# Third attention layer: project queries and keys once, copy them into four row groups by DMA, and place the next batch's projections in the tail of the batch before

### Which function is being tuned?

```python
def _L3_attn_ref(x, W_attn, W_proj):
    N_HEAD = 4
    B, T, C = x.shape
    hs = C // N_HEAD
    qkv = x @ W_attn
    q, k, v = jnp.split(qkv, 3, axis=2)
    q, k, v = (to_heads(q), to_heads(k), to_heads(v))
    scale = 1.0 / np.sqrt(hs)
    att = jnp.einsum('bhqd,bhkd->bhqk', q, k) * scale
    att = jnp.where(causal, att, jnp.finfo(att.dtype).min)
    att = jax.nn.softmax(att, axis=-1)
    y = jnp.einsum('bhqk,bhkd->bhqd', att, v)
    y = y.transpose(0, 2, 1, 3).reshape(B, T, C)
    return y @ W_proj

t = t + _L3_attn_ref(_ln_t(t), L3_attn_W_attn, L3_attn_W_proj)
```

### What does the change do?

The weights lose their four repetitions: `w_qkv` holds the queries, keys and values of all four heads, 128 columns each. A unit projects all heads of queries, keys or values for 512 tokens, so a batch has 6. ScalarE takes the high part and VectorE the low part of each, once, to `f_once_q` and `f_once_k`, and SyncE copies them by DMA to the two row groups each in which they are wanted, in three pieces (256, 256 and 512 tokens); steps 0, 8 and 16 of the scores wait for the pieces. Four of the next batch's units stand behind the turned inverse of query block 6, two behind that of block 7, ahead of the output projection. The fourth pair of token tiles is turned at step 32 in place of behind block 6. The tokens' tile `f_xT` is no longer double. The load of the last weights is issued behind the copies of batch 0. In the last expert layer a ring of buffers that lived in the weights' place has two of its four in a tile of its own.

```diff
-    k.w_qk = Split(k, "w_qk", [P, 2, HEADS, P], ctx)
-    k.w_v = Split(k, "w_v", [P, C], ctx)
+    k.w_qkv = Split(k, "w_qkv", [P, 4, P], ctx)
...
-    UNITS = 18
+    UNITS = 6
...
-        xT = Split(k, "f_xT", [P, 2 * N], ctx)
-        qk = [[sb(f"f_{n}{h}", [P, N], F32R) for h in range(HEADS)] for n in "qk"]
+        xT = Split(k, "f_xT", [P, N], ctx)
+        once = [Split(k, "f_once_" + n, [P, N], ctx) for n in "qk"]
+        spread_to = [sb(f"f_{n}", [P, HEADS, N], F32R) for n in "qk"]
+        qk = [[t[:, h] for h in range(HEADS)] for t in spread_to]
...
-        units = [(2, 0, 0), (2, 0, 1)] + [(w, h, half) for half in range(2) for w in range(2) for h in range(HEADS)]
-        unit_banks = (0, 1, 2, 3, 6, 7)
+        units = [(1, 0), (0, 0), (1, 1), (0, 1), (2, 0), (2, 1)]
+        UNIT_BANKS = (1, 2, 3, 0, 1, 2)
+        unit_bank = lambda u: ps[:, UNIT_BANKS[u]]
+        PIECES = ((0, slice(0, 256)), (0, slice(256, 512)), (1, slice(512, 1024)))
+        TIMES_MOVED = 8
...
             def _(sp):
-                weights.load(sp)
+                def move(w, piece, part, low):
+                    for other in range(2):
+                        group = 2 * other + low if w == 0 else 2 * low + other
+                        cols = PIECES[piece][1]
+                        sp.dma_start(spread_to[w][32 * group:32 * group + 32, :, cols].bitcast(F32), part[:, cols].bitcast(F32)).then_inc(spread[piece], 16)
+
+                for b in range(B):
+                    if b:
+                        sp.wait_ge(s_ready, b * STEPS)
+                    for piece, (half, _) in enumerate(PIECES):
+                        for u, w in ((2 * half, 1), (2 * half + 1, 0)):
+                            sp.wait_ge(hi_taken, b * 4 + u + 1)
+                            move(w, piece, once[w].hi, 0)
+                        for u, w in ((2 * half, 1), (2 * half + 1, 0)):
+                            sp.wait_ge(proj_taken, b * UNITS + u + 1)
+                            move(w, piece, once[w].lo, 1)
+                    if b == 0:
+                        weights.load(sp)
...
+                def project(b, u):
+                    w, half = units[u]
+                    if u < 4:
+                        pe.wait_ge(x_high, (b + 1) * TWOS)
+                        pe.wait_ge(x_low, (b + 1) * TWOS)
+                        if b:
+                            pe.wait_ge(prob_ready, b * STEPS - (1 if UNIT_BANKS[u] < 2 else 0))
+                    else:
+                        pe.wait_ge(proj_taken, b * UNITS + u - 3)
+                    x = [part[:, half * 512:half * 512 + 512] for part in (xT.hi, xT.lo)]
+                    left = k.w_qkv.hi[:, w], k.w_qkv.lo[:, w]
+                    product(t, unit_bank(u), left, x).then_inc(proj_ready, 1)
+
+                for u in range(UNITS):
+                    project(0, u)
+
                 for b in range(B):
...
+                    pe.wait_ge(proj_taken, b * UNITS + UNITS)
+                    if b:
+                        pe.wait_ge(added, b * 2)
+                    for kb in range(QT):
+                        mm = t.transpose(TR[:, kb], vT[:, kb * P:kb * P + P], k.ident[:])
+                    mm.then_inc(v_ready, 1)
 
                     def scores(n):
...
-                        if n < 4:
-
-                            pe.wait_ge(proj_taken, b * UNITS + last_unit(n) + 1)
-                        elif n == 4:
-                            pe.wait_ge(proj_taken, b * UNITS + UNITS)
+                        if n in (0, 8, 16):
+                            pe.wait_ge(spread[n // 8], (b + 1) * 16 * TIMES_MOVED)
...
+                        if n == STEPS and b + 1 < B:
+                            pe.wait_ge(prob_ready, b * STEPS + STEPS - 1)
+                            turn_x(b + 1, 3)
...
                                 turn_inv(qi)
+                                if b + 1 < B and qi == QT - 2:
+                                    for u in range(4):
+                                        project(b + 1, u)
+                    if b + 1 < B:
+                        project(b + 1, 4)
+                        project(b + 1, 5)
                     pe.wait_ge(y_taken, b * QT + QT)
...
+                def take_low(b, u):
+                    w, half = units[u]
+                    hi, lo = once[w].hi[:, cols(half)].bitcast(F32), once[w].lo[:, cols(half)]
+                    dve.wait_ge(hi_taken, b * 4 + u + 1)
+                    if b:
+                        for piece in ((0, 1), (2,))[half]:
+                            dve.wait_ge(spread[piece], b * 16 * TIMES_MOVED)
+                    if w:
+                        v.tensor_tensor(lo, unit_bank(u), hi, ALU.subtract).then_inc(proj_taken, 1)
+                    else:
+                        v.scalar_tensor_tensor(lo, unit_bank(u), SCALE, hi, ALU.mult, ALU.subtract).then_inc(proj_taken, 1)
...
+                        if n == STEPS and b + 1 < B:
+                            low(b + 1, 3)
+                        if n == STEPS + 2 and b + 1 < B:
+                            for u in range(4):
+                                take_low(b + 1, u)
...
+                def take_high(b, u):
+                    w, half = units[u]
+                    act.wait_ge(proj_ready, b * UNITS + u + 1)
...
+                    s.activation(once[w].hi[:, cols(half)], unit_bank(u), ACT.Copy,
+                                 scale=1.0 if w else SCALE).then_inc(hi_taken, 1)
```

More of the change, by code:

```diff
@@ L120, in place_weights @@
                (k.w1, a["w1"]), (k.w3, a["w3"]),
-               (k.w_qk, a["w_qk"]), (k.w_v, a["w_v"])]
+               (k.w_qkv, a["w_qkv"])]
 def place_last_weights(k, ctx):
@@ L1620, in gelu_experts @@
         weighted = [sb(f"weighted{i}", [P, T]) for i in range(RING)]
-        w_hi = [flat2(part)[:, i * T:i * T + T] for part in (k.w_qk.hi, k.w_qk.lo) for i in range(RING // 2)]
+        w_hi = [flat2(k.w_qkv.hi), flat2(k.w_qkv.lo)] + [sb(f"weighted_hi{i}", [P, T], F32R)[:] for i in range(RING - 2)]
         w_lo = [sb(f"weighted_lo{i}", [P, T], F32R)[:] for i in range(RING)]
@@ L1869, in attention3 @@
         weights = Splitting(k, "f_weights", k.split_last, [k.y[:, i * E * H3:(i + 1) * E * H3] for i in range(2)])
-        of_x, of_hi = sb("f_of_x", [P, 2]), sb("f_of_hi", [P, 2])
-        names = ("consts", "proj_ready", "hi_taken", "proj_taken", "v_ready", "v_taken", "s_ready", "max_ready", "prob_ready",
+        names = ("proj_ready", "hi_taken", "proj_taken", "v_ready", "v_taken", "s_ready", "max_ready", "prob_ready",
                  "t_ready4", "t_ready5", "t_taken4", "t_taken5", "o_ready", "wide_ready", "i_ready", "i_taken", "y_taken",
@@ L1874, in attention3 @@
                  "x_turned", "x_high", "x_low")
-        (consts, proj_ready, hi_taken, proj_taken, v_ready, v_taken, s_ready, max_ready, prob_ready, t_ready4, t_ready5, t_taken4, t_taken5,
+        (proj_ready, hi_taken, proj_taken, v_ready, v_taken, s_ready, max_ready, prob_ready, t_ready4, t_ready5, t_taken4, t_taken5,
          o_ready, wide_ready, i_ready, i_taken, y_taken, z_ready, added, pair_weighed, pair_added, counted, agreed, rooted,
@@ L1878, in attention3 @@
         gathered = [k.sem(f"f_gathered{i}") for i in range(RING)]
+        spread = [k.sem(f"f_spread{i}") for i in range(3)]
         OUT, INV = [ps[:, 6 + i, 0:P] for i in range(2)], [ps[:, 6 + i, P:2 * P] for i in range(2)]
@@ L1920, in attention3 @@
         OUT_LAG = LAG + HEADS
-        units = [(2, 0, 0), (2, 0, 1)] + [(w, h, half) for half in range(2) for w in range(2) for h in range(HEADS)]
-        unit_banks = (0, 1, 2, 3, 6, 7)
-        unit_bank = lambda u: ps[:, unit_banks[u % len(unit_banks)]]
-        last_unit = lambda bank: max(u for u in range(UNITS) if unit_banks[u % len(unit_banks)] == bank)
-        TURN_V = 6
+        units = [(1, 0), (0, 0), (1, 1), (0, 1), (2, 0), (2, 1)]
[3 more added lines that the diff above has]
+        TIMES_MOVED = 8
         cols = lambda half: slice(half * 512, half * 512 + 512)
@@ L1931, in attention3, with x_place @@
         FIRST_QI = 3
-        COUNT_AT, ROOT_AT, INVERT_AT, NORM_AT = 9, 18, 18, 19
+        COUNT_AT, ROOT_AT, INVERT_AT = 9, 18, 18
+        NORM_AT = (19, 23, 27, 29)
         def turned_x(b, j):
-            return ps[:, j if b == 0 else 6 + (FIRST_QI + j) % 2, 256:512]
+            return ps[:, j, 256:512] if b == 0 else ps[:, 6 + (FIRST_QI + j) % 2, 256:512] if j < 3 else ps[:, 0, 256:512]
         def joins(b, qi):
[L1939 to L1943, removed]
+            return b + 1 < B and FIRST_QI <= qi < FIRST_QI + TWOS - 1
+        def x_place(part, j):
+            return part[:].rearrange("c (h w) -> c w h", w=W)[:, 8 * j:8 * j + 8]
         def gather(g, b, n):
@@ L1979, in _ @@
                     gather(g, 0, n)
[L1980 to L1984, removed]
                 for n in range(RING, 2 * M):
@@ L1987, in _ @@
                     gather(g, 0, n)
-                pool.wait_ge(consts, 16)
```

(58 more changed lines are left out.)

### What did one profiled run look like?

One profiled execution on the slowest core, in us unless ns is written; L12 is line 12 of the kernel. 1 busy time (PEld: TensorE's weight loads), 2 busy tenths in 40 slices (PEclk: granted clock), 3 DMA queues, 4 the chain that ended last, 5 costly groups with the idle time before them and its releaser, 6 DMA issues. The chain is left out here.

```text
span 1113.1 us, 21527 instructions
## 1 busy us (share of the span) xinstructions
PE 922.0 (83%) x7153; PEld 753.3 (68%) x7154; DVE 767.8 (69%) x1992; ACT 633.9 (57%) x1447; POOL 274.5 (25%) x357
## 2 busy tenths in 40 slices
PE   4599999785663799999538798989999659999998
PEld 4477888764643799999526575675766437778785
DVE  6465766786478644444349878878788647889997
ACT  0154444364460055555328668868687648888885
POOL 2176000100002654444279888000000000000000
PEclk7799999986875599999859899999999789999999
DMA  9333000000002022222211010000000025554430
GB/s 358 113 117 123 5 0 1 1 1 1 0 1 76 5 63 62 61 61 62 81 45 58 25 30 25 1 1 1 2 1 1 1 50 120 115 108 96 94 85 19
DMA packets 34661, 57.64 MB, mean 52 GB/s; under 512 B 5234, under 2 KB 19970, under 8 KB 33432
## 3 DMA queue, kind: packets, MB, share of 16 engines
q1 hardware_dynamic: 30232, 47.72, 15.8%
q0 software_dynamic: 4352, 8.92, 3.4%
HBM read 47.58 MB, written 9.04 MB: 51 GB/s over the span
## 5 line engine op out<-in xcount | busy, mean ns | idle before, releaser
L2063 PE MATMUL psum<-ident,f_prob 128*128 128x128 f32 x576 | 94.0, 291 | 25.3 <-DVE f_probT L2168 11.6
L2255 ACT ACTIVATE f_prob<-psum,f_neg_max 128x128 f32<-128x128 f32 (+7 forms) x128 | 95.2, 745 | 19.2 <-DVE f_neg_max L2162 17.6
L2162 DVE TENSOR_REDUCE f_neg_max<-psum 128x1 f32<-128x128 f32 (+7 forms) x128 | 94.8, 746 | 15.8 <-PE psum L2049 14.5
L1747 ACT ACTIVATE e_hid<-psum,f_b 128x512 f32<-128x512 f32 x128 | 87.5, 691 | 30.0 <-PE psum L91 28.2
L1815 DVE TENSOR_TENSOR e_weighted<-e_hid,e_gate_all 128x512 f32<-128x512 f32 x128 | 87.4, 684 | 10.9 <-DMA e_gate_all<-gate_rows 10.9
L1559 DVE TENSOR_TENSOR e_hid<-e_gate,psum 128x342 f32<-128x342 f32 x72 | 36.8, 511 | 80.5 <-ACT e_gate L1519 77.7
L2063 PEld LDWEIGHTS psum<-ident,f_prob 128*128 128x128 f32 x576 | 65.3, 148 | 33.8 <-issue 16.6
L1432 POOL DMA_INDIRECT e_x_in<-x_rows,e_gather_from x72 | 68.1, 946 | 80.7 <-PE psum L1453 74.6
L1524 ACT COPY e_hidT<-psum 128x128 f32<-128x128 f32 (+1 forms) x216 | 42.7, 271 | 54.1 <-PE psum L1467 54.1
L1948 POOL DMA_INDIRECT f_y_in<-y_rows,pair_slot x64 | 63.1, 986 | 36.2 <-POOLq L1421 18.9
L2047 PE MATMUL psum<-f_k,f_q 128*128 128x512 f32 (+3 forms) x192 | 69.6, 421 | 1.1 <-ACT f_prob L2255 1.1
(11 more groups left out here) (395 smaller groups left out, 2605.7 us busy)
## 6 DMA issues: line engine op xcount, KB each, us to landing
e_gate_all<-gate_rows SPq DMA_DIRECT2D x16, 1024.0 KB, 11.3
y_rows<-e_y_out SPq DMA_DIRECT2D x72, 64.0 KB
conv_x<-in_x_conv SPq DMA_DIRECT2D x3, 1216.0 KB, 9.3
conv_taps<-in_taps SPq DMA_DIRECT2D x3, 1024.0 KB, 16.6
b_stage<-in_w SPq DMA_DIRECT2D x4, 684.0 KB, 4.0
resid<-in_x_tok SPq DMA_DIRECT2D x1, 2048.0 KB, 21.8
x_rows<-y SPq DMA_DIRECT2D x1, 2048.0 KB, 9.1
y<-in_f SPq DMA_DIRECT2D x2, 1024.0 KB, 4.8
```

The costliest lines, as they stand in the source:

```text
L1747: s.activation(hid[n % HID][:], ps[:, n % 4], ACT.Gelu, bias=k.f1_b[:, n:n + 1]).then_inc(hid_taken, 1)
L2063: mm = t.transpose(TR[:, place(n, kb)], prob[n % 4][:, kb * P:kb * P + P], k.ident[:])
L2162: v.tensor_reduce(neg_max[:, n:n + 1], sc(n), AX.X, ALU.max, negate=True).then_inc(max_ready, 1)
L2255: s.activation(prob[n % 4][:, 0:(n // HEADS + 1) * P], sc(n), ACT.Exp, bias=neg_max[:, n:n + 1], accum_out=total[:, n:n + 1]).then_inc(pro ...
```

### How long did it take before?

| | before |
|---|---|
| median of 3 runs | 1115.25 us (1111.15 to 1116.38) |
| the profiled execution | 1114.8 us, its span 1113.1 us |
| busy share of the span: PE / DVE / ACT / POOL | 83% / 69% / 57% / 25% |
| mean granted clock of TensorE over the span | 0.895 of full speed |
| third attention, first units of batch 0 to last scores | 578.7 to about 856 us |
| 654.0 to 673.0 us (handover to batch 1): PE / DVE / ACT busy | 16.1 / 14.6 / 11.5 us, granted clock 1.00, DMA share 0.11 |
| 798.8 to 817.0 us (handover to batch 3): PE / DVE / ACT busy | 15.9 / 14.3 / 11.5 us, granted clock 1.00, DMA share 0.00 |
| 745.0 to 798.8 us (steps of batch 2): PE / DVE / ACT busy | 48.9 / 43.0 / 43.4 us, granted clock 0.94 |

### Faster or slower?

Run time went up by 1.1%.

The changed kernel took 1125.66 us (median of 4 runs, 1123.2 to 1133.36), the kernel before 1113.76 us beside it. The ratio of the two is 1.011, with a 95% interval of 1.0085 to 1.0136: slower by about 1.1%, or 12 us, where faster was forecast, and above the predicted range.

What follows compares the result with a forecast made beforehand. The prediction took each handover between batches to be bound by projections on TensorE and VectorE in turn, some 15.5 us. It summed 1115 - 28 (handovers) - 5 (batch 0) + 3 (late pieces), near 1085 us, range 1073 to 1101.

Steps and rivals of the forecast that it cites:

- What bounds the handover: Between two batches of the third layer's attention only projections run, some 15.5 us of TensorE and VectorE in turn, three times.
- The saving: First maximum near 806.5 in place of 816.1: 9.5 us at each of three handovers, 28 us; batch 0 saves 4 to 6.
- The rate of the copies: 4.2 MB of copies per batch move at 230 GB/s; the last piece lands near 817.5, before the seventeenth scores at 820.5.
- the nearest row: The profile row from which the copies' rate was taken: 2,048 KB in 9.1 us, 230 GB/s.
- The term for late pieces: Allowance for copies landing after the scores need them: 2 us a batch, entered as +3 us in the sum.
- The way in which it would be slower: Copies landing on only 32 partitions run at half rate; scores stall 14 us every batch, about 1128 us; slower 0.06.

### Why was the prediction wrong?

The prediction had the change faster by 29 us, at 1085 us; it was slower by 12.

**The main cause.** The copies of queries and keys arrive late. They moved 4.19 MB for each batch at 129 GB/s, and TensorE stood still 39.4 us over the four batches until they had landed. With the copies left out and everything else of the change kept (the scores then read other data, with matmuls of the same shapes), the kernel took 1077.1 us against 1114.1 before. With the same copies, whole computation and all, written to every fourth partition in place of blocks of 32 neighbours, it took 1076.5 us. So the entire loss, 48.5 to 49.2 us against these two, hangs on the layout onto which the copies write. What in a layout makes it slow is shown only in part. Copies that gather rows from all 128 partitions into a block of 32 or 64 were dear (1125.7 and 1125.0 us). A block of 64 whose rows stay on their partition (1089.1 us), and rows that move far onto all 128 partitions (1081.4 us), were mild, and these two read only 64 partitions with each copy. Whether it hurts that the rows move far, or that 128 partitions are read into a block, stays open, and so does the path of the hardware.

**What bounds the handover: right.** The prediction read the stretch between two batches as projections only, 15.5 us, filled by 18 units (projections of 512 tokens each) where 6 would do. After the change the first scores came 4.7 us behind the start of the output projection, 15.1 before.

**The saving: right, a little low.** It was put at 9.5 us for each of three handovers and 4 to 6 for batch 0. Without copies a batch followed the other after 61.0 us in place of 71.8 (first scores at 742.1 and 813.9 us before), 10.8 us less, and the total was 37 us in place of 33.

**The rate of the copies: the step that failed.** The copies go in three pieces, and the seventeenth scores are the first that need the last one. The prediction took 230 GB/s from the nearest row, one transfer of 2 MB from SBUF to DRAM that reads all 128 partitions in long rows, and concluded that the last piece lands 20 us after the first issue, 3 us ahead of its use. It landed 32.4 us after it, and the stretch from the first to the seventeenth scores grew from 14.6 to 23.0 us. The row was no match: it has other ends, other packets (these are of 1 and 2 KB) and above all it doesn't gather the rows of 128 partitions onto a block of 32. Onto every fourth partition the same copies did reach what the prediction had counted on, about 238 GB/s, and the time, 1076.5 us, lay within its range. The term for late pieces was put at 2 us a batch, yet the sum has only 3 us for all four, where 2 us a batch would be 8; it measured 8.2 to 8.9 us in batches 1 to 3 and 13.6 in batch 0, where the waits were 3.9, 2.6 and 7.2 us, together 39.4.

**The way in which it would be slower: named, and given 0.06.** The prediction said that copies onto only 32 partitions at a time might run at half the rate, with 1128 us as the time; 1125.7 was measured. The rate was near (129 GB/s for 115), but that the time came so close was in part luck: it is a stall of 14 us less the 9.5 us saved, three times, without a stall in batch 0, and the waits were 8.2 to 8.9 us in these three batches, 13.6 in batch 0, and some 9 us of the loss were no waits at all. The chance was too low: nothing in the trace spoke for 230 rather than 115 GB/s in this form of copy, and the margin was 3 us of 23. As to the reason it was half right. Neither the number of partitions written (64 in a block: 1125.0 us; 32 spread out: 1076.5 us) nor a block as target by itself (rows in place, 64 partitions read and written: 1089.1 us) makes the low rate; both dear kernels have the block together with rows gathered from all 128 partitions.

The Trainium skill, SBUF - State Buffer, section Door 1, says that partitions 0 to 63 reach the same 8 of 16 ports as 0 to 31, and so the same rate. The two equal times of blocks of 32 and 64 (1125.7 and 1125.0 us) agree, and so does the higher rate on every fourth partition, about 238 GB/s, as these lie on all 16 ports by the same section's port map. Its figure for 0..31, 189 GB/s, is near the 191 to 211 GB/s at which a block of 32 was written from DRAM here. The 129 GB/s of these copies within SBUF are well below it, and the port count of the target doesn't explain them by itself.

**A second price that was not in the sum.** The waits themselves are 39.4 us, but 48.5 us separate 1125.7 from 1077.1. In batch 3, first to last scores took 52.6 us with the late copies (809.9 to 862.5) and 39.9 with the copies on every fourth partition (775.8 to 815.7): 12.7 more, of which 7.4 are waits for copies in that stretch. (From the first scores of batch 0 to those of batch 3 it was 32.2 us more, of which 28.2 are waits, so in batch 3 the part beyond the waits is larger than elsewhere.) In batch 3 the granted clock was 0.56, 0.73 and 0.91 in turn, near the lower level of 1.2 GHz at first (0.5) and then a mix with the upper, while in the faster kernel it was 1.00; the scores of 384 columns took 0.67 us each in place of 0.42. That the clock is the rest of the 48.5 us, some 9 us, is read from these rows, not tried by itself.

### What carries over to other kernels?

A transfer that moves work off an engine puts a deadline on the DMA engines: compute from the trace when each piece is first needed and what rate that asks for, and where the margin is a few microseconds, measure the rate in exactly the form in which it is used (both ends, which partitions, which row goes where), as a row of another form can be off by almost two. When a sum over partitions allows any order of the rows, choose the order that spreads each copy over the partitions and leaves each row near its source (the two were not told apart fully, and this order has both): here that was one slice, `group:P:4` in place of `32 * group:32 * group + 32`, and it turned a loss of 12 us into a gain of 38.6 (1115.0 to 1076.5 us). Work with slack placed in the tail of the stage before did give what the rows promised, so a slow whole need not mean a wrong half.

### What was not expected of the hardware?

- 4.19 MB in packets of 1 and 2 KB, within SBUF, took 32.4 us onto blocks of 32 partitions, and about 17.6 us onto every fourth partition, with the number of partitions written by each copy, bytes, packet size and order the same.
- From DRAM the form of the target made no difference to the time, 1102.6 us (block of 32) and 1101.1 us (every fourth partition), with intervals of 0.9875 to 0.9930 and 0.9854 to 0.9888 of the time before. It did make one to the rate of the third piece, 211 and 329 GB/s, for which TensorE waited in batch 0 at most. What costs some 25 us against SBUF onto every fourth partition is seen mostly in the first two pieces, in packets of 1 KB, for which nearly all of its waits were: 141 to 156 GB/s from DRAM in their first 6 us in batch 3 in either form, and 198 GB/s from SBUF. Why DRAM gives less there was not tried.
- Issuing one such copy kept SyncE for 0.60 us or more, 24 of them for 15.7 to 16.2 us, where a plain load of weights took it 0.33 us. Onto every fourth partition this sets the pace of the first two pieces: the DMA engines were busy for a share of 0.60 only.
- Where TensorE had waited here, the granted clock was low: 0.56 in the 8.1 us behind a wait of 0.80 us and with one of 3.01 us at its end, against 1.00 in the same steps of the kernel in which the copies came in time.
- Two kernels whose copies read 64 partitions moved their third piece at the same 211 GB/s with the DMA engines busy for a share of 1.00 and 0.94, though one wrote a block of 64 with every row in place and the other all 128 partitions with rows from far away. Copies that read 128 and wrote every fourth partition moved at 307 GB/s in the like stretch.
